# Splitting the late weights on GpSimd, and another order of the first loads and copies, in a fused graph-attention kernel

### Which function is being tuned?

```python
def _L0_gnn_ref(input_graph, adj, Wq, bq, Wk, bk, Wv, bv, beta):
    q = split_heads(input_graph @ Wq + bq)
    k = split_heads(input_graph @ Wk + bk)
    v = split_heads(input_graph @ Wv + bv)
    scores = einsum('bhqd,bhkd->bhqk', q, k) / sqrt(HD)
    scores = scores + beta * adj[:, None]
    scores = where(adj[:, None] > 0, scores, -9000000000000000.0)
    probs = softmax(scores, axis=-1)
    return merge_heads(einsum('bhqk,bhkd->bhqd', probs, v))

def _L1_gnn_ref(h, adj, W_left, W_right, W_lin, b_lin, ln_a, ln_b):
    for l in range(2):
        m_left, m_right = h @ W_left[l].T, h @ W_right[l].T
        u_left, u_right = h @ m_left.T / sqrt(384), h @ m_right.T / sqrt(384)
        u = u_left on and above the diagonal (times adj), u_right below it (times adj transposed)
        att = exp(u) * adj, each row divided by its sum
        h = relu(layer_norm(att @ (h @ W_lin[l].T + b_lin[l]), ln_a[l], ln_b[l]))
    return h

x = layernorm(x + _L0_gnn_ref(x, adj, ...))
x = layernorm(x + _L1_gnn_ref(x, adj, ...))
```

### What does the change do?

The low halves of chunks 15 to 26 are made by GpSimd, behind its constants, and count on a semaphore of their own; those that waited for all 27 low halves wait for both counts. SP issues the adjacency of the first group behind the loads of chunk 14, and the loads of chunks 15 to 26 and of the constants behind it. ACT makes nine high halves ahead of the first copy of q and k instead of 15, four behind the first copy, four behind the second, and the last ten behind the third. DVE scales the bias of q after nine low halves, then makes the next six, then the mask bias, and no others.

```diff
--- before.py
+++ after.py
@@ -257,6 +257,7 @@
         stage_loaded = [sem(f"stage_loaded{which}") for which in range(NW)]
         w_hi_ready = sem("w_hi_ready")
         w_lo_ready = sem("w_lo_ready")
+        w_lo_late = sem("w_lo_late")
         pool_consts = sem("pool_consts")
         bq_scaled = sem("bq_scaled")
         masks_set = sem("masks_set")
@@ -276,7 +277,8 @@
         CHUNKS = NW * FB
 
         CHUNKS_QK, CHUNKS0, CHUNKS1 = 2 * FB, 3 * FB, 5 * FB
-        CHUNKS_PART = (CHUNKS - CHUNKS1) // FB
+
+        CHUNKS_PART = 4
 
 
         def thirds(t, n, pattern):
@@ -396,7 +398,8 @@
                 sp.wait_ge(probs_parked[b].sem, apart(sp, g.value(probs_parked[b], 16 * NQ)))
 
                 if g.first:
-                    sp.wait_ge(w_lo_ready, CHUNKS)
+                    sp.wait_ge(w_lo_ready, CHUNKS1)
+                    sp.wait_ge(w_lo_late, CHUNKS - CHUNKS1)
                 if not g.first:
                     sp.wait_ge(pv_done.sem, apart(sp, g.value(pv_done, b + 1 - G)))
                 fetch(probsT[:, b].rearrange("p i h q -> p (i h q)"), probs_area[b], pT_moved[b])
@@ -445,8 +448,11 @@
 
             def more_weights(g, part):
                 if g.first:
+                  if part == 0:
                     load_weights(sp, range(0, CHUNKS_QK, 2))
-                    load_weights(sp, range(CHUNKS_QK, CHUNKS))
+                    load_weights(sp, range(CHUNKS_QK, CHUNKS1))
+                  else:
+                    load_weights(sp, range(CHUNKS1, CHUNKS))
                     sp.dma_start(blin[:], blin_rows).then_inc(consts_loaded, 16)
                     sp.dma_start(ln0[:], ln0_cols).then_inc(consts_loaded, 16)
                     sp.dma_start(ln1[:], ln1_rows).then_inc(consts_loaded, 16)
@@ -466,6 +472,7 @@
                 if past: load_x1(past)
                 if gone: store(gone)
                 if ahead: load_adj0(ahead)
+                if ahead: more_weights(ahead, 1)
                 if now: fetch_probs(now, 0)
                 if behind: park_x1(behind)
                 if now: park_probs(now, 1)
@@ -498,6 +505,11 @@
                 nc.gpsimd.tensor_tensor(tri[a * SQ:(a + 1) * SQ], own, own, ALU.mult).then_inc(masks_set, 1)
             pool.wait_ge(masks_set, 2 + NQ)
             nc.gpsimd.sem_inc(pool_consts, 1)
+
+            for c in range(CHUNKS1, CHUNKS):
+                pool.wait_ge(w_hi_ready, c + 1)
+                nc.gpsimd.tensor_tensor(w_lo[:, c // FB, c % FB], stage[c], w_hi[:, c // FB, c % FB].bitcast(F32),
+                                        ALU.subtract).then_inc(w_lo_late, 1)
 
             def power(g, out_, in_, which, source, ready, n):
                 pool.wait_ge(source.sem, g.value(source, n))
@@ -556,9 +568,9 @@
 
             def more_weights(g, part):
                 if g.first:
-                    w_high(CHUNKS1 + part * CHUNKS_PART, CHUNKS1 + (part + 1) * CHUNKS_PART)
-
-            w_high(0, CHUNKS1)
+                    w_high(CHUNKS0 + part * CHUNKS_PART, CHUNKS0 + (part + 1) * CHUNKS_PART if part < FB - 1 else CHUNKS)
+
+            w_high(0, CHUNKS0)
             act.wait_ge(bq_scaled, 1)
 
             def copy_qk(g, blk):
@@ -684,11 +696,10 @@
 
             def more_weights(g, part):
                 if g.first:
-                    w_low((0, CHUNKS1)[part], (CHUNKS1, CHUNKS)[part])
-                    if part == 0:
-                        dve.wait_ge(consts0_loaded, 48)
-                        nc.vector.tensor_scalar(bqk[:, 0], bqk[:, 0], Q_SCALE, None, ALU.mult).then_inc(bq_scaled, 1)
-
+                    w_low(0, CHUNKS0)
+                    dve.wait_ge(consts0_loaded, 48)
+                    nc.vector.tensor_scalar(bqk[:, 0], bqk[:, 0], Q_SCALE, None, ALU.mult).then_inc(bq_scaled, 1)
+                    w_low(CHUNKS0, CHUNKS1)
 
             def split_x(g):
                 dve.wait_ge(xT_loaded.sem, g.value(xT_loaded, 16))
@@ -952,7 +963,6 @@
                 if past: z_stats(past, 1)
                 if leaving: copy_hlin(leaving, 0, 0)
                 if ahead: make_bias(ahead)
-                if ahead: more_weights(ahead, 1)
                 if last: h1_low(last, 0)
                 if leaving: gate_u(leaving, 0)
                 if last: h1_low(last, 1)
@@ -1041,7 +1051,8 @@
 
             def make_n(g, l, p):
                 if l == 0 and g.first:
-                    pe.wait_ge(w_lo_ready, CHUNKS)
+                    pe.wait_ge(w_lo_ready, CHUNKS1)
+                    pe.wait_ge(w_lo_late, CHUNKS - CHUNKS1)
                 tile, = take(g, "n", l, p)
                 if l == 0:
                     pe.wait_ge(x1T_split.sem, g.value(x1T_split, G))
```

### What did one profiled run look like?

The page is one execution under the profiler, slowest core; times in us unless marked ns, Lnnn a source line. Parts: engine busy times, 40 slices in busy tenths (PEclk is TensorE's granted clock), DMA queues, the critical chain, the costliest instruction groups (busy, mean ns, idle before and its releaser), DMA issues.

```text
span 2514.9 us, 85299 instructions
## 1 busy us (share of the span) xinstructions
PE 2459.4 (98%) x26648; PEld 2311.8 (92%) x26648; DVE 2212.3 (88%) x7836; ACT 1576.1 (63%) x5468; POOL 524.5 (21%) x655
## 2 busy tenths in 40 slices
PE   6899999999999999999999999999999999999996
PEld 5899999999999999999999999999999999999985
DVE  5788988988988989989889889889899889889885
ACT  5566666666666666666666666666666666666653
POOL 0011221221221221221221221211212212212223
PEclk7999999999999999999999999999999999999998
DMA  5777777777777677677677677677777777777762
GB/s 190 222 223 216 209 229 211 207 234 208 208 234 210 202 234 210 203 231 213 204 227 216 204 224 218 208 218 217 216 215 214 222 214 207 229 210 207 228 189 73
DMA packets 373446, 531.44 MB, mean 211 GB/s; under 512 B 107408, under 2 KB 299408, under 8 KB 373392
## 3 DMA queue, kind: packets, MB, share of 16 engines
q1 hardware_dynamic: 372528, 529.96, 71.2%
q10 hardware_dynamic: 864, 0.79, 0.1%
HBM read 304.09 MB, written 226.49 MB: 211 GB/s over the span
## 4 chain that ended last, share of the span: by engine, by line
PE 94%; DVE 2%; DMA 2%; SPq 1%; issue 1%; POOL 0%; ACT 0%; POOLq 0%; DVEq 0%; ACTq 0%
PE ps L974 24%; PE ps L975 23%; PE ps L976 23%; PE ps L1063 8%; PE ps L1082 6%; PE ps L1024 4%; PE ps L1037 4%; SPq L383 1%; DMA probsT<-probs_area 0%; SPq L325 0%; DVE scored L750 0%; DMA o<-o_area 0%; DMA adj<-in_adj 0%; DVE w_lo L681 0%; POOL res L530 0%
## 5 line engine op out<-in xcount | busy, mean ns | idle before, releaser
L974 PE MATMUL ps<-hT_hi,w_lo 128*128 128x256 f32 x2304 | 686.9, 298 | 4.9 <-DVE hT_lo L718 4.9
L975 PE MATMUL ps<-hT_lo,w_hi 128*128 128x256 f32 x2304 | 642.1, 279 | 0.0
L976 PE MATMUL ps<-hT_hi,w_hi 128*128 128x256 f32 x2304 | 641.5, 278 | 0.0
L581 ACT ACTIVATE scored<-scored,neg_max 128x128 f32<-128x128 f32 x1536 | 593.6, 391 | 40.9 <-DVE inv_sum L774 34.3
L601 ACT ACTIVATE nT<-ps 128x512 f32<-128x512 f32 x384 | 230.1, 599 | 472.5 <-PE ps L976 470.9
L974 PEld LDWEIGHTS ps<-hT_hi,w_lo 128*128 128x128 f32 x2304 | 434.4, 189 | 38.9 <-issue 21.7
L975 PEld LDWEIGHTS ps<-hT_lo,w_hi 128*128 128x128 f32 x2304 | 434.4, 189 | 16.9
L976 PEld LDWEIGHTS ps<-hT_hi,w_hi 128*128 128x128 f32 x2304 | 434.0, 188 | 0.0
L750 DVE CUSTOM_DVE_ANT_0 scored<-ps,bias 128x128 f32<-128x128 f32 x1536 | 336.3, 285 | 2.8 <-PE ps L1024 2.8
L974 PE MATMUL ps<-xT_hi,w_lo 128*128 128x256 f32 x1152 | 326.2, 283 | 7.0 <-DVE xT_lo L705 6.0
L976 PE MATMUL ps<-xT_hi,w_hi 128*128 128x256 f32 x1152 | 326.1, 283 | 0.0
(11 more groups left out here) (100 smaller groups left out, 5305.6 us busy)
## 6 DMA issues: line engine op xcount, KB each, us to landing
probs_area<-scored SPq DMA_DIRECT2D x512, 192.0 KB, 3.0
probsT<-probs_area SPq DMA_DIRECT2D x128, 768.0 KB, 4.9
xT_raw<-in_xT SPq DMA_DIRECT2D x64, 384.0 KB, 4.2
o_area<-turned SPq DMA_DIRECT2D x512, 48.0 KB, 1.7
o<-o_area SPq DMA_DIRECT2D x128, 192.0 KB, 3.3
x_nat<-in_x SPq DMA_DIRECT2D x64, 384.0 KB, 4.2
x1T_area<-turned SPq DMA_DIRECT2D x256, 96.0 KB, 2.2
x1T<-x1T_area SPq DMA_DIRECT2D x64, 384.0 KB, 3.1
```

The source lines that it names most:

```text
L581: last = nc.scalar.activation(scored[:, b, :, n], scored[:, b, :, n], ACT.Exp, bias=neg_max[:, b, n:n + 1], scale=-1.0, accum_out=row_sum[ ...
L974: nc.tensor.matmul(out_, a_lo, b_hi, start=start, stop=False)
L975: nc.tensor.matmul(out_, a_hi, b_lo, start=False, stop=False)
L976: return nc.tensor.matmul(out_, a_hi, b_hi, start=False, stop=stop)
```

### How long did it take before?

| | |
|---|---|
| time, median of 3 runs | 2517.72 us (2517.07 to 2519.55) |
| the profiled execution, its time | 2516.62 us |
| the profiled execution, its span | 2514.9 us |
| mean granted clock of PE | 0.989 |
| PE busy | 2459.4 us (98%) |
| DVE busy | 2212.3 us (88%) |
| ACT busy | 1576.1 us (63%) |
| POOL busy | 524.5 us (21%) |
| chain that ended last | PE 94%, DVE 2%, DMA 2%, SPq 1% |

### What was predicted before the run?

The prediction took the kernel to be bound by PE (98% busy), with only the fill open to change. Masking 7.5 us and exponentials 5.6 us earlier gave a gain of say 6.8 us, all passed on: 2511.0 us, range 2507.0 to 2515.0.

### Faster or slower?

The kernel needs nearly the same time, 0.31% less.

The kernel takes 2509.66 us (median of 8 runs, 2506.69 to 2513.56), against 2517.87 us before (8 runs, 2514.09 to 2519.61). The ratio is 0.9969, 95% interval 0.9958 to 0.998, a gain of 5.0 to 10.6 us; by the medians it is 8.2 us. The profiled execution has a span of 2505.4 us, 9.5 us less than before. Its busy times hardly differ: PE 2455.6 us, DVE 2209.5 us, ACT 1574.5 us, POOL 535.0 us (10.5 us more). So work has moved and idle time has gone.

What follows compares the result with a forecast made beforehand.

Steps and rivals of the forecast that it cites:

- the change acts only in the fill: Start of the pipeline, first 50 us or so, where PE waits at a low clock; all of the gain is passed on.
- the adjacency would land while DVE is still at its own 15 low halves: Adjacency load, issued ahead of 12 weight loads and three of constants; removes DVE's 6.51 us wait, until 22.01.
- the scores to start 2.2 us earlier: First scores on PE: ACT's copies start near 12.9, end near 19.0; scores start some 2.2 us before 21.27.
- the scores take 1.66 us: First scores on PE, between the end of ACT's copies and DVE's masking: a duration of 1.66 us.
- masking starts near 20.9 us: First masking on DVE, once the scores are in: near 20.9 instead of 28.37, 7.5 us earlier.
- the exponentials start near 23.7 us: First exponential on ACT, behind ten more high halves (4.6 us): near 23.7 instead of 29.33, 5.6 us earlier.
- The rival, in which GpSimd and DVE slow each other: Low halves take twice as long, fetch at 42 us or later, PE's clock low: 2523 us; slower had chance 0.04.
- the forecast's 12.7: GpSimd's 12 low halves at 1.062 us each, 12.7 us; from 17 us done near 30, ahead of the fetch near 35.
- The forecast gain of 6.8 us: Whole kernel: between 5.6 and 7.5 us, say 6.8, led by DVE's masking with PE's second scores, and by ACT.
- the 5.6 of the exponentials: Lower end of the forecast gain: exponentials on ACT begin near 23.7 instead of 29.33, 5.6 us earlier.
- the 7.5 of the masking: Upper end of the forecast gain: DVE begins to mask near 20.9 instead of 28.37, 7.5 us earlier.

### Why was the prediction right?

The prediction was 2511.0 us (2507.0 to 2515.0) with a chance of 0.75 of faster by over 0.2%; the kernel took 2509.66 us. The main cause is the one it named: the fill of the pipeline, the first steps in which not all stages have work. Before, the first masking of scores on DVE waited for the adjacency until 22.01 us and then stood behind 12 low halves of weights, until 28.37; with the low halves on GpSimd, the adjacency loaded earlier and ACT's copies earlier it starts at 19.67, and the first transposition behind it comes 8.5 us earlier. All eight kernels, with the times of two events from one trace each and the gain against before by the medians:

| change against the kernel before | first masking, us | first transposition, us | transposition earlier by, us | ninth transposition earlier by, us | kernel faster by (medians), us |
|---|---|---|---|---|---|
| none | 28.37 | 35.50 | | | |
| all three parts | 19.67 | 27.02 | 8.5 | 9.0 | 8.2 |
| all but the low halves on GpSimd | 25.31 | 32.44 | 3.1 | 3.3 | 3.7 |
| all but the early adjacency | 24.70 | 31.84 | 3.7 | 2.1 | 3.5 |
| all but ACT's order | 22.98 | 30.10 | 5.4 | 3.6 | 5.4 |
| only the low halves on GpSimd | 24.13 | 30.55 | 5.0 | 5.6 | 5.0 |
| only the early adjacency | 23.14 | 29.56 | 5.9 | 1.7 | 5.9 |
| only ACT's order | 28.25 | 35.39 | 0.1 | -2.8 | 0.8 (not measurable) |

The last column is the median of before in the same comparison (2517.87, 2518.07 or 2519.11 us) less that of the kernel. It differs from the gain at the first transposition by 0.7 us at most. That is closer than the runs can show: the 95% intervals of these gains reach 2.2 to 2.8 us to either side. In the kernel with all but the low halves on GpSimd the trace had, besides, lost 1.7 us ahead of anything that the edit moves. In the column of the ninth transposition a minus means later than before.

Single executions follow the first transposition less closely. In each of the profiled ones the lead at the ninth transposition (145 to 157 us) is kept to the last of the 128 within 0.1 us; so what the fill gains is passed on. But between the first and the ninth the lead changed: it grew by 0.2 to 0.7 us in the three in which the granted clock of PE from 120 to 140 us was 1.00, as before, and shrank by 1.6 to 4.3 us in the four in which it was 0.91. Whether the clock is the cause of that, and how often it happens, the traces, one of each kernel, don't show.

The first masking is not all that stands ahead of the first transposition. From the one to the other it took 7.1 us in the five kernels in which PE's scores of the second graph ran at least in part at the low clock (1.45 to 1.67 us), and 6.4 us in the two in which they took 0.95 us (only the low halves on GpSimd, only the early adjacency). With all three parts they took 0.95 us as well, but DVE then waited 0.84 us for ACT's exponentials.

Point by point:

- That the change acts only in the fill, and that all of it is passed on to the end: right by the medians, within their 2 to 3 us. The fill is longer than the 50 us that the forecast gave it: in both profiles, before and after, PE was busy without a break only from 140 us on (to 2000 us), and up to there single executions still lost or won some of the lead.
- That the adjacency would land while DVE is still at its own 15 low halves: right. With the load issued at 7.58 us instead of 15.02, it was in at 13.9 and DVE has no wait for it; with the load late again DVE waited 4.84 us and the kernel lost 4.9 us.
- That ACT's copies would come early enough for the scores to start 2.2 us earlier: right in kind, too small. They started 2.9 us earlier, at 18.39 instead of 21.27. From the start of the first copy to the end of the last, the forecast had 6.1 us (12.9 to 19.0) and the trace 5.6 us (12.65 to 18.24). The forecast took 0.45 us for each high half, a duration; in a row the next one starts after 0.41 us, and the next instruction behind a copy after 0.36 us, though a copy lasts 0.47. Both could be read from the trace before.
- That the scores take 1.66 us: this step failed. The duration was read at the low clock. The shorter wait of PE (1.57 us instead of 4.07) kept the granted clock at 1.00, and the scores took 0.95 us. By itself this is worth nothing: with ACT's order alone the scores took 0.95 us too, and the kernel was not measurably faster. What the clock is worth on the path comes from the scores of the second graph, which the forecast did not price: 0.7 us between masking and transposition (7.1 against 6.4).
- That masking starts near 20.9 us, when the scores are in: off by 1.2 us. The scores were in at 19.34 and masking started at 19.67, and what held it at the end was the mask bias, not the scores. The sum had no price for DVE and GpSimd working at the same time.
- That the exponentials start near 23.7 us, behind ACT's last ten high halves: the right limit, 1.5 us too late. They started at 22.25: the ten high halves took 4.12 us instead of 4.6 (0.41 us each again), and the last copy ended 0.8 us earlier. This limit has become the one that sets the first transposition, which waited 0.84 us for ACT.
- The rival, in which GpSimd and DVE slow each other, so that GpSimd's low halves take twice as long and hold the first fetch, at 2523 us: half of it happened. GpSimd needed 11.9 us for its 12 low halves (17.18 to 29.04), no more than the forecast's 12.7, and was done 4.6 us ahead of the fetch. But DVE paid: the two instructions of the mask bias took 1.10 and 1.11 us, against 0.28 and 0.48 where they ran before GpSimd's first low half (with ACT's copies late). In the kernel after this moved masking by about 0.3 us (19.34 to 19.67, with the usual hand-over in it) and cost nothing in the end, since DVE waited 0.84 us for ACT behind it; that is luck, for with the adjacency late it stood on the path with 1.3 us, 2.11 instead of 0.8. The price of 2523 us had no sum behind it: low halves of twice the length would have ended near 42.4 us, about where the first fetch stood before (42.14).

The forecast gain of 6.8 us, taken between the 5.6 of the exponentials and the 7.5 of the masking, was thus 1.4 us short of the measured 8.2. The traces put it so: masking came 8.7 us earlier, the way from there to the transposition was 0.6 us shorter by the clock of the second scores, and 0.8 us went to the wait for ACT, 8.5 us in all. As ACT had the last word, the term that was mis-sized is ACT's time, 1.5 us too long at the first exponential (a start at 23.7 and the 4.8 us measured from there to the transposition would have given 28.5 instead of 27.02, a gain of 7.0 us); the clock of the first scores is not on that path. The runs of one kernel spread over 4 to 7 us, so differences of under 2 us between kernels are read from the traces alone.

The Trainium skill, page "SBUF — State Buffer", section "Who interferes with whom", says that a DVE instruction with two SBUF inputs contends with a GpSimd instruction that reads SBUF, and that one of DVE's 2-port modes, which a tensor_scalar can enter, contends with GpSimd as well: whichever comes first holds the shared ports, and the other waits until it is done. The traces agree: both instructions of the mask bias, started while GpSimd subtracts, last about as long as one of GpSimd's subtractions (1.0 us), and they are slow in both other kernels in which they meet (0.78 and 1.11 us with only the low halves on GpSimd; 1.01 and 1.10 us with the adjacency late). The masking, which reads one input from PSUM and one from SBUF, took 0.29 us with GpSimd at work and 0.28 without, as that section has it for an instruction with at most one SBUF input outside the 2-port modes.

### What carries over to other kernels?

Where several things must be in before a stage can start, undoing one part of a change and doing one part alone measure different things: here the same reordering brought the first transposition forward by 3.1 us with the other two parts in place and by 0.1 us without them. Look for the event at which the waits meet (here the first masking), list what arrives there and when, and forecast the latest arrival, with the clock of the new schedule and the time from the start of one instruction to the start of the next, instead of the durations of the old one. Then ask what limits the stage behind it, as ACT did here. In a kernel bound by one engine throughout, early events in the trace show which part of a start-up change gives what, where the kernel's own time can't tell 2 us; but follow the lead to an event behind the whole fill as well, as it changed by up to 4.3 us on the way here.

### What did the runs show of the hardware that was not expected?

- Work moved to GpSimd slows some of DVE's instructions that run beside it: a tensor_scalar of 128x256 from 0.28 to 1.10 us, a scalar_tensor_tensor from 0.48 to 1.11 us, and in the kernel after a cast of 128x768, started at 28.72 while GpSimd's last subtraction ran until 29.04, from 0.52 to 0.74 us. GpSimd's own 12 subtractions took 1.0 us each, about what its products of the same size took in the kernel before (1.06 us).
- A subtraction of 128x384 costs GpSimd 1.0 us and DVE 0.47 us in a row. The move alone gained 5.0 us all the same: in the kernel after, GpSimd had been idle for 13.59 us ahead of it, and its results are there 4.6 us ahead of the first fetch.
- The granted clock can fall some time after the wait. With the early adjacency alone PE waited 2.45 us ahead of the first scores, which still took 0.95 us at full clock; then, with no further wait, the clock was 0.52 from 22 to 23 us and 0.50 from 23 to 24. In the trace with the low halves back on DVE it waited 2.25 us ahead of the first projection, which started at full clock and was at 0.50 from 12 to 14 us. Waits of 1.57 us (three kernels) left the clock at 1.00 in the matmuls behind them, and after waits of 2.77, 4.07 and 4.25 us the scores took 1.66 or 1.67 us. So look at the clock of the work behind the first matmuls too; one profile of each kernel doesn't tell how much of this would come again.
